# Gating of sequence 0 inside the last feed-forward pair, with the experts' first up products directly behind its last down product

## The chip, the cores and the metric

One core of a Trainium2 chip runs the whole program. The metric is the device time of one execution in microseconds (us); of several runs the median counts. The engines are TensorE (PE in the profile; PEld is its weight load), VectorE (DVE), ScalarE (ACT), GpSimd (POOL) and SyncE (SP, which only issues DMAs here). They run their own instruction streams and wait for one another by semaphores.

## What is computed

A small language model over 8 sequences of 512 tokens with 128 channels, in float32: a token layer (embedding, softmax attention, feed-forward of 512), a tower of 4 layers (causal linear attention by buckets, feed-forward), and a mixture of 8 experts. The experts get `h`, the token layer's output plus the tower's. With no sparsity, every expert works on every token, and the top two gate probabilities only scale the input:

```python
logits = jnp.einsum('btd,de->bte', x, Wg)
probs = jax.nn.softmax(logits, axis=-1)
top_p, _top_i = jax.lax.top_k(probs, K)
top_p = top_p / jnp.sum(top_p, axis=-1, keepdims=True)
b2_sum = jnp.sum(b2, axis=0)
out = jnp.zeros_like(x)
for i in range(K):
    w_in = x * top_p[..., i:i + 1]
    h = jax.nn.gelu(jnp.einsum('btd,edf->ebtf', w_in, W1) + b1[:, None, None, :], approximate=False)
    out = out + jnp.einsum('ebtf,efd->btd', h, W2) + b2_sum
```

Here `x` is the layer-normalised `h`, K is 2, and `out` is added to `h`.

## The kernel before, in words

The 8 sequences go through the token layer and the tower as 4 pairs (0 to 3); within a pair, s = 0 or 1 names the sequence, so that pair 3 holds sequences 6 and 7. Activations lie in SBUF with 128 tokens on the partitions, four tiles of them for a sequence, and are transposed by TensorE (four 128 x 128 products with the identity, L265) where channels must lie on the partitions. Every order is written out by hand: each engine has its own program, and `wait_ge` and `then_inc` on semaphores tie them together. PSUM has 8 banks of 512 columns. In the feed-forward of the tower, banks 0 and 1 (`TB`) take transposes, 2 to 5 (`ZB`) the up products, 6 and 7 (`YB`) the down products.

**Feed-forward of a pair** (`feed_forward`, L1432). Eight steps u = 0 to 7, four blocks of 128 hidden channels for each of two sequences. The up product of a block is three products (high and low parts of input and weight, L1413 to L1415, `ff_up`); ScalarE applies GELU (L1176) and the down product (L1443) sums into `YB`. Up products run two steps ahead. After the fourth down product of a sequence ScalarE adds the bias (`ff_bias`, L1142), TensorE transposes back (`ff_transposes`), and VectorE adds the result to `x` (the residual, L836) and raises `t_free` by a mark (L837). VectorE's `prepare` (L652) normalises the next pair's input.

**Gate of a sequence.** POOL adds `x` to `h_tok` (L550); VectorE takes the statistics (`gate_stats`, L846, L851); POOL normalises (`gate_norm`, L556 to L561) into `gx`; TensorE transposes it, ScalarE copies it (`gate_transposed`, L1163), TensorE forms the logits (L1430); VectorE takes the two largest and their gap (`gate_top`, L860, L862); POOL raises e to the gap (`gate_ratio`, L568, L569), VectorE inverts (L867), POOL scales the input (`gate_input`, L573); TensorE transposes it, ScalarE and VectorE split it into high and low parts (L1280, L1025). For sequences 1 to 7 this runs inside the experts' units of the sequence before, and the ratios come to all partitions by a DMA. For sequence 0 TensorE spreads the ratios with products (L1633) and ScalarE copies them (`ratios`, L1283). Of that, the part up to the logits lies in the last pair's feed-forward of the last layer, the rest behind it.

**Experts** (`experts`). For each sequence 32 units (8 experts, 4 blocks): an up product (L1641 to L1643), VectorE's product with the ratios (`second`, L1031), two GELUs on ScalarE (L1300, L1301), VectorE's sum of the two (L1050), and a down product (L1678 whole, or split in three with POOL's help, L589, L592). TensorE runs three units ahead. Unit 0 of sequence 0 waits for the split input and, in the program of before, for the residuals of both sequences of pair 3:

```python
            input_transposes(0, True)
            pe.wait_ge(d_start, (STARTS + 1) * 16)
            pe.wait_ge(moe_split, 2 * LAYERS)
            pe.wait_ge(x1_ready, 1)
            for s in range(2):
                pe.wait_ge(t_free[s], (1 + 2 * LAYERS) * PAIRS + 1)
            for u in range(lead):
                up(0, u)
            experts(0, first=True)
```

Of the kernel before, what the change touches and what calls it, by code (L numbers as in the profile page):

```python
# [7 lines left out]
P = 128  # L8
# [59 lines left out]
def build(nc, ids, emb, pos, consts, tok_w, tok_rows, attn_w, attn_bo, ffn_w, moe_up, moe_dn, moe_down, moe_c, out):  # L68
# [7 lines left out]
    with ctx:  # L76
# [108 lines left out]
        def bank(i):  # L185
# [9 lines left out]
        FIRST_GTB, FIRST_GLB = 1, 2  # L195
# [43 lines left out]
                             "out_ready"))  # L239

# [91 lines left out]
        def _(pool):  # L332
# [219 lines left out]
            def gate_norm(stp, b):  # L552

                hs = h_tok[:, seq(b), :]
                pool.wait_ge(gst_ready, b + 1)
                pool.tensor_tensor(st_nmean[0][:, :], st_mean[0], minus_t[:, :], ALU.mult)  # L556
                stp.done(pool.tensor_tensor(st_ve[0][:, :], st_var[0], eps_t[:, :], ALU.add))
                stp.done(pool.tensor_tensor(st_rs[0][:, :], st_ve[0][:, :], mhalf_t[:, :], ALU.pow))
                pool.tensor_tensor(st_nb[0][:, :], st_nmean[0][:, :], st_rs[0][:, :], ALU.mult)
                stp.done(pool.tensor_tensor(xs[:, :, :], hs, spread(st_rs[0]), ALU.mult))  # L560
                pool.tensor_tensor(gx[:, :, :], xs[:, :, :], spread(st_nb[0]), ALU.add).then_inc(gx_ready, 1)  # L561
# [9 lines left out]
            def gate_input(b):  # L571
                pool.wait_ge(p1_ready, b + 1)
                pool.tensor_tensor(xs[:, :, :], gx[:, :, :], spread(p1), ALU.mult).then_inc(xs_ready, 1)  # L573
# [40 lines left out]
            pool.wait_ge(nT_ps[0], (1 + 2 * LAYERS) * PAIRS)  # L614
# [15 lines left out]
        def _(dve):  # L630
# [237 lines left out]

            def layer_phases(layer, first=False, last=False):
# [52 lines left out]
                def ff_sum(stp, layer, pair, s):  # L922
                    dve.wait_ge(yT_ps[s], layer * PAIRS + pair + (PAIRS + 1))
                    residual(stp, s, pair, TB[s])
# [4 lines left out]
                def ff_residual(pair, s):  # L929
# [4 lines left out]
                    ff_sum(stp, layer, pair, s)  # L934
                    if not last:
                        ff_stats(stp, layer, pair, s)
                    stp.close()
# [83 lines left out]
            layer_phases(LAYERS - 1, last=True)  # L1021

            def input_lo(b):
                dve.wait_ge(x1_hi_ready, b + 1)
                dve.tensor_tensor(x1_lo[:, turn(b)], bank(GTB), x1_hi[:, turn(b)].bitcast(F32),  # L1025
                                  ALU.subtract).then_inc(x1_ready, 1)
# [36 lines left out]
            gate_share(0)  # L1063
            input_lo(0)
# [10 lines left out]
        def _(act):  # L1075
# [84 lines left out]

            def gate_transposed(b, src=GTB):
# [9 lines left out]
            def feed_forward(k, f, first=False, last=None, tok=False, layer=None):  # L1171

                for u in range(2 * J):
# [4 lines left out]
                    if tok and u in TOK_INPUT:  # L1178
# [11 lines left out]
                    if u == 6 and last == "gating":  # L1190
                        gate_transposed(0, FIRST_GTB)
                    if u == 7:
# [84 lines left out]

            def input_hi(b):
                act.wait_ge(xs_ps, b + 1)
                act.activation(x1_hi[:, turn(b)], bank(GTB), ACT.Copy).then_inc(x1_hi_ready, 1)  # L1280

            def ratios(b):
                act.activation(rb[:, turn(b)], bank(GLB), ACT.Copy).then_inc(rb_first, 1)  # L1283

# [28 lines left out]
            input_hi(0)  # L1313
            ratios(0)
# [8 lines left out]
        def _(pe):  # L1323
# [93 lines left out]
            def ff_transposes(f, s):  # L1417
                pe.wait_ge(yT_ready[s], f + 1)
                transposes(pe, TB[s], lambda t: yT[s][:, t * P:(t + 1) * P]).then_inc(yT_ps[s], 1)
# [3 lines left out]
            def gate_transposes(b, dst=GTB):  # L1423
                pe.wait_ge(gx_ready, b + 1)
                transposes(pe, dst, lambda t: gx[:, t, :]).then_inc(gxT_ps, 1)
# [7 lines left out]

            def feed_forward(k, f, first=False, last=None):

                for u in range(2 * J):
# [15 lines left out]
                    if u == 5:  # L1452
                        if last is None:
                            pe.wait_ge(h_split[0], f + 2)
                        elif last == "attention":
                            pe.wait_ge(hT_ready[0], k + 2)
                        else:
                            pe.wait_ge(t_free[0], k + 1)
# [21 lines left out]
            def layer_phases(layer, first=False, last=False):  # L1480
# [137 lines left out]
                if last:  # L1618
                    pe.wait_ge(t_free[1], layer * (2 * PAIRS) + 3 * PAIRS)
                    ff_transposes(layer * PAIRS + (2 * PAIRS - 1), 1)  # L1620
# [5 lines left out]

            def input_transposes(b, first=False):

                pe.wait_ge(xs_ready, b + 1)
                ins = transposes(pe, GTB, lambda t: xs[:, t, :])  # L1630
                if first:
                    for t in range(T):
                        ins = pe.matmul(bank(GLB)[:, t * P:(t + 1) * P], ratio[:, t:t + 1].broadcast_to([P, P]), ident,  # L1633
                                        start=True, stop=True)
                ins.then_inc(xs_ps, 1)
# [134 lines left out]
```

## Time and profile before

| | us |
|---|---|
| median of 3 runs (1101.18 to 1103.98) | 1102.91 |
| the profiled execution | 1102.86 |
| its span, first to last instruction | 1100.9 |

| engine | busy us | share | instructions |
|---|---|---|---|
| TensorE | 1040.8 | 95% | 5416 |
| TensorE weight load | 753.4 | 68% | 5416 |
| VectorE | 776.7 | 71% | 2288 |
| ScalarE | 742.1 | 67% | 1345 |
| POOL | 681.9 | 62% | 1000 |

The token layer takes about the first 200 us, the tower the time to about 683, the experts the rest. The granted TensorE clock, as a mean over the span, is 0.988 of full speed. Busy shares are means over stages with different limits; what a change in one stage is worth is read from that stage. A product's record on TensorE overlaps the next one's, so the distance between two starts, not the length of a record, is what it takes in a full stream.

### The profile page before, as it was taken

The numbers are of one execution on the slowest core, as the hardware profiler recorded it, in microseconds if no ns is written. First come the engines' busy times: TensorE is split into PE (matmuls) and PEld (weight loads), VectorE is DVE, ScalarE is ACT, GpSimd is POOL, SyncE is SP. The second block draws the span as 40 slices with busy tenths as digits, with TensorE's granted clock in tenths as the row PEclk, the third lists the DMA queues.
The fourth block names the chain that finished last, engine by engine and source line by source line (L and its number), as shares of the span: only waits on it lengthen the run. The fifth ranks groups of instructions, "written<-read, shape, count | busy, mean of one in ns | idle before, by whom it ended". The sixth has DMA issues, their size and how long they took to land.

```text
span 1100.9 us, 19579 instructions
## 1 busy us (share of the span) xinstructions
PE 1040.8 (95%) x5416; PEld 753.4 (68%) x5416; DVE 776.7 (71%) x2288; ACT 742.1 (67%) x1345; POOL 681.9 (62%) x1000
## 2 busy tenths in 40 slices
PE   5999988799999999899989998999999999999998
PEld 3767655686668766786668765676666767676765
DVE  2576589776557844676557732788888888888886
ACT  2555647465567555675557554788988889898886
POOL 7733367876238642776248713496868778786856
PEclk9999998799999999999999999899999999999999
DMA  4200000001000000001000000000000000000000
GB/s 132 73 1 1 1 0 20 1 0 42 0 21 1 13 29 15 5 0 41 0 20 1 1 0 1 1 10 11 10 10 10 10 13 6 19 10 10 10 11 10
DMA packets 14030, 15.58 MB, mean 14 GB/s; under 512 B 5152, under 2 KB 10144, under 8 KB 13856
## 3 DMA queue, kind: packets, MB, share of 16 engines
q1 hardware_dynamic: 12960, 12.93, 4.0%
q0 software_dynamic: 1024, 2.10, 0.7%
q8 instruction: 21, 0.34, 0.1%
q14 instruction: 25, 0.20, 0.1%
HBM read 12.91 MB, written 2.11 MB: 14 GB/s over the span
## 4 chain that ended last, share of the span: by engine, by line
PE 42%; issue 18%; POOL 14%; ACT 13%; DVE 12%; POOLq 1%; DVEq 0%; DMA 0%; ACTq 0%
ACT pr L1301 6%; PE ps L1443 6%; PE ps L265 5%; PE ps L1678 5%; ACT ps L1300 4%; POOL cm L480 4%; DVE hT L1031 3%; PE ps L1498 3%; POOL rstd L342 2%; PE ps L1531 2%; PE ps L1541 2%; PE ps L1515 2%; PE ps L1413 2%; PE ps L1415 2%; PE ps L1414 2%
## 5 line engine op out<-in xcount | busy, mean ns | idle before, releaser
L1300 ACT ACTIVATE ps<-ps,c_moe 128x512 f32<-128x512 f32 x256 | 168.6, 659 | 45.2 <-DVE hT L1031 44.8
L1031 DVE TENSOR_TENSOR hT<-ps,rb 128x512 f32<-128x512 f32 x256 | 174.3, 681 | 14.5 <-PE ps L1643 13.7
L1301 ACT ACTIVATE pr<-hT,c_moe 128x512 f32<-128x512 f32 x256 | 183.6, 717 | 0.0
L1443 PE MATMUL ps<-g,w_f 128*128 128x512 f32 x320 | 163.8, 593 | 0.6
L1641 PE MATMUL ps<-x_hi,w_up_hi 128*128 (+1 forms) x256 | 149.2, 583 | 3.8 <-DVE kT L1050 2.2
L480 POOL TENSOR_TENSOR cm<-cm 128x136 f32<-128x136 f32 x192 | 90.6, 472 | 49.1 <-DVE cm L889 36.6
L1176 ACT ACTIVATE g<-ps,b_all 128x512 f32<-128x512 f32 x128 | 85.9, 688 | 51.9 <-PE ps L1415 51.7
L340 POOL TENSOR_TENSOR st_nmean<-st_mv,minus_t 128x4 f32<-128x4 f32 x80 | 16.0, 200 | 165.3 <-DVE st_mv L647 165.3
L836 DVE TENSOR_TENSOR x<-ps,x 128x512 f32 (+1 forms) x64 | 44.2, 691 | 91.1 <-PE ps L265 72.1
L1413 PE MATMUL ps<-x_hi,w_hi 128*128 128x512 f32 x160 | 101.7, 636 | 1.7 <-DVE x_lo L664 1.7
L1050 DVE TENSOR_TENSOR qT<-ps,pr 128x512 f32<-128x512 f32 x128 | 88.0, 688 | 20.1 <-ACT pr L1301 18.7
L1643 PE MATMUL ps<-x_hi,w_up_lo 128*128 (+1 forms) x256 | 101.6, 397 | 0.0
L1050 DVE TENSOR_TENSOR kT<-ps,pr 128x512 f32<-128x512 f32 x128 | 87.9, 686 | 18.6 <-ACT pr L1301 18.1
L1642 PE MATMUL ps<-x_lo,w_up_hi 128*128 (+1 forms) x256 | 100.8, 394 | 0.0
L592 POOL TENSOR_TENSOR hid_lo<-qT,hid_hi 128x512 fp32r<-128x512 f32 x72 | 92.9, 1290 | 4.7
L589 POOL TENSOR_TENSOR hid_hi<-qT,one_t 128x512 fp32r<-128x512 f32 x56 | 58.4, 1042 | 46.7 <-DVE qT L1050 46.7
L1678 PE MATMUL ps<-kT,w_down 128*128 128x512 f32 x144 | 74.1, 596 | 1.1 <-ACT yT L1287 1.0
L1641 PEld LDWEIGHTS ps<-x_hi,w_up_hi 128*128 128x128 f32 x256 | 48.7, 190 | 38.4 <-issue 33.1
L592 POOL TENSOR_TENSOR hid_lo<-kT,hid_hi 128x512 fp32r<-128x512 f32 x56 | 72.5, 1295 | 2.8
L1642 PEld LDWEIGHTS ps<-x_lo,w_up_hi 128*128 128x128 f32 x256 | 48.9, 191 | 31.5 <-issue 26.7
L1443 PEld LDWEIGHTS ps<-g,w_f 128*128 128x128 f32 x320 | 59.2, 188 | 15.4 <-ACT g L1176 2.3
L265 PEld LDWEIGHTS ps<-con,n 128*128 128x128 f32 x352 | 42.4, 143 | 39.0 <-issue 36.8
(159 smaller groups left out, 2573.3 us busy)
## 6 DMA issues: line engine op xcount, KB each, us to landing
w_f<-ffn_w SPq DMA_DIRECT2D x5, 515.5 KB, 3.3
w_up<-moe_up SPq DMA_DIRECT2D x4, 512.0 KB, 3.9
out<-h_tok SPq DMA_DIRECT2D x8, 256.0 KB, 2.3
rb<-ratio_rows SPq DMA_DIRECT2D x7, 256.0 KB, 5.0
w_la<-attn_w SPq DMA_DIRECT2D x4, 257.0 KB, 2.7
w_dn<-moe_dn SPq DMA_DIRECT2D x4, 256.0 KB, 4.7
w_down<-moe_down SPq DMA_DIRECT2D x1, 1024.0 KB, 10.3
x<-emb,idx POOLq DMA_INDIRECT x32, 2.6
```

The costliest lines, as they stand in the source:

```text
L480: ins = pool.tensor_tensor(cm[s][:, u, 0:CW], cm[s][:, u - 1, 0:CW], cm[s][:, u, 0:CW], ALU.add)
L592: pool.tensor_tensor(hid_lo[HB[i]][:, :], src, hid_hi[HB[i]][:, :].bitcast(F32), ALU.subtract).then_inc(hid_split, 1)
L1031: dve.tensor_tensor(z2[u % 2][:, :], bank(MZB[u % 4]), rb[:, turn(b)], ALU.mult).then_inc(mz2_ready, 1)
L1050: dve.tensor_tensor(hid[u % 4][:, :], bank(MZB[u % 4]), g2[u % 2][:, :], ALU.add).then_inc(mh_ready, 1)
L1300: act.activation(bank(MZB[u % 4]), bank(MZB[u % 4]), ACT.Gelu, bias=b1)
L1301: act.activation(g2[u % 2][:, :], z2[u % 2][:, :], ACT.Gelu, bias=b1).then_inc(mg_ready, 1)
L1413: pe.matmul(dst, w1_hi[:, w], h_hi[s], start=True, stop=False)
L1443: ins = pe.matmul(bank(YB[s]), w_f[:, FF + j * P:FF + (j + 1) * P], g[u % 4][:, :], start=(j == 0), stop=(j == J - 1))
L1641: pe.matmul(dst, w_up_hi[:, w], x1_hi[:, turn(b)], start=True, stop=False)
L1642: pe.matmul(dst, w_up_hi[:, w], x1_lo[:, turn(b)], start=False, stop=False)
L1643: pe.matmul(dst, w_up_lo[:, w], x1_hi[:, turn(b)], start=False, stop=True).then_inc(mz_ps, 1)
L1678: ins = pe.matmul(bank(MYB), w_down[:, w:w + P], hid[u % 4][:, :], start=(u == 0), stop=(u == E * J - 1))
```

## The change

In the last layer the gate of sequence 0 moves ahead. POOL's sum waits only for pair 0's residual, and the normalised input goes to `aff[0]`, no longer to `n[0]` (`gx_of`). VectorE takes the statistics between pairs 1 and 2, whose loop is written out for that. In pair 3 TensorE transposes the gate's input at the head and forms the logits in step 1, both in bank 0; in step 4 it spreads the ratios (bank 0) and transposes the scaled input (bank 1); sequence 6's transposes go from step 5 to step 6, into bank 1, behind the input's low part. ScalarE's copies come after steps 0, 5 and 6. Behind pair 3's last down product come the experts' up products 0 and 1, then sequence 7's transposes (bank 4), then up product 2; sequence 7's residual lies on VectorE inside the experts' unit 0.

```diff
-        FIRST_GTB, FIRST_GLB = 1, 2
+        FIRST_GTB, FIRST_XTB, LAST_YTB = 0, 1, 4
...
+        def gx_of(b):
+            return aff[0] if type(b) is int and b == 0 else gx
...
             pool.wait_ge(t_free[0], 2 * LAYERS * PAIRS + 2)
-            pool.wait_ge(nT_ps[0], (1 + 2 * LAYERS) * PAIRS)
...
                 def ff(pair, first_pair=False, last_pair=False):
-                    if not (last and last_pair):
+                    gating = last and last_pair
+                    if not gating:
                         prepare(pair, ff_k(pair))
-                    else:
-                        gate_stats(0)
                     if not first_pair:
                         ff_residual(pair - 1, 1)
+                    if gating:
+                        gate_top(0, FIRST_GTB)
+                        gate_share(0)
+                        input_lo(0, FIRST_XTB)
                     if not last_pair:
                         ff_split(pair + 1, 0)
-                    ff_residual(pair, 0)
+                    ff_residual(pair, 0, FIRST_XTB if gating else None)
...
                 ff(0, first_pair=True)
-                with dve.Fori(1, PAIRS - 1) as pair:
-                    ff(pair)
+                if last:
+                    ff(1)
+                    gate_stats(0)
+                    ff(2)
+                else:
+                    with dve.Fori(1, PAIRS - 1) as pair:
+                        ff(pair)
                 ff(PAIRS - 1, last_pair=True)
-                if last:
-                    gate_top(0, FIRST_GLB)
-                    ff_residual(PAIRS - 1, 1)
...
+                    if first and u == 0:
+                        ff_residual(PAIRS - 1, 1, LAST_YTB)
...
+                    if u == 0 and last == "gating":
+                        gate_transposed(0, FIRST_GTB)
                     if u == 1 and not first:
                         ff_bias(f - 1, 1)
-                    if u == 5:
+                    if last == "gating":
+                        if u == 4:
+                            ff_bias(f, 0)
+                        if u == 5:
+                            input_hi(0, FIRST_XTB)
+                        if u == 6:
+                            ratios()
+                    elif u == 5:
...
+            def first_ratios():
+
+                pe.wait_ge(gden_ready, 1)
+                for t in range(T):
+                    pe.matmul(bank(FIRST_GTB)[:, t * P:(t + 1) * P], ratio[:, t:t + 1].broadcast_to([P, P]), ident,
+                              start=True, stop=True)
+
             def feed_forward(k, f, first=False, last=None):
 
+                if last == "gating":
+                    pe.wait_ge(t_free[0], k + 1)
+                    gate_transposes(0, FIRST_GTB)
...
-                    if last == "gating" and u == 4:
-                        pe.wait_ge(t_free[1], k + 1)
-                        gate_transposes(0, FIRST_GTB)
-                    if last == "gating" and u == 6:
-                        logits(0, FIRST_GLB)
+                    if last == "gating":
+                        if u == 1:
+                            logits(0, FIRST_GTB)
+                        if u == 4:
+                            pe.wait_ge(t_free[1], k + 1)
+                            first_ratios()
+                            input_transposes(0, FIRST_XTB)
+                        if u == 6:
+                            pe.wait_ge(x1_ready, 1)
+                            ff_transposes(f, 0, FIRST_XTB)
...
-            input_transposes(0, True)
             pe.wait_ge(d_start, (STARTS + 1) * 16)
             pe.wait_ge(moe_split, 2 * LAYERS)
-            pe.wait_ge(x1_ready, 1)
-            for s in range(2):
-                pe.wait_ge(t_free[s], (1 + 2 * LAYERS) * PAIRS + 1)
-            for u in range(lead):
-                up(0, u)
+            pe.wait_ge(rb_first, 1)
+            up(0, 0)
+            pe.wait_ge(t_free[0], (1 + 2 * LAYERS) * PAIRS + 1)
+            up(0, 1)
+            ff_transposes((1 + LAYERS) * PAIRS - 1, 1, LAST_YTB)
+            up(0, 2)
             experts(0, first=True)
```

TensorE at the hand-over, from pair 3's seventh down product to the experts' first up product, before (g2, g3 are the GELU results of steps 6 and 7, yT1 is sequence 7's result, nrm0 the scaled input, nrm1 the gate's transposed input):

```order
L1443 MATMUL ps<-g2,w_f 128x512 [waits g_ready]
L1430 MATMUL ps<-c_moe,nrm1 128x8 [waits gxT_ready]
L1430 MATMUL ps<-c_moe,nrm1 128x8 x3
L1443 MATMUL ps<-g3,w_f 128x512 [waits g_ready]
L265 MATMUL ps<-con,yT1 128x128 [waits yT_ready_1,t_free_1]
L265 MATMUL ps<-con,yT1 128x128 x3
L265 MATMUL ps<-con,nrm0 128x128 [waits xs_ready]
L265 MATMUL ps<-con,nrm0 128x128 x3
L1633 MATMUL ps<-con,ratio 128x128 x4
L1641 MATMUL ps<-x1_hi,w_up_hi 128x512 [waits t_free_0,x1_ready,t_free_1,moe_split,d_start]
L1642 MATMUL ps<-x1_lo,w_up_hi 128x512
L1643 MATMUL ps<-x1_hi,w_up_lo 128x512
```

And in the change, from the same down product on:

```order
L1471 MATMUL ps<-g2,w_f 128x512 [waits g_ready]
L268 MATMUL ps<-con,yT0 128x128 [waits yT_ready_0,x1_ready]
L268 MATMUL ps<-con,yT0 128x128 x3
L1471 MATMUL ps<-g3,w_f 128x512 [waits g_ready]
L1659 MATMUL ps<-x1_hi,w_up_hi 128x512 [waits rb_first,moe_split,d_start]
L1660 MATMUL ps<-x1_lo,w_up_hi 128x512
L1661 MATMUL ps<-x1_hi,w_up_lo 128x512
L1659 MATMUL ps<-x1_hi,w_up_hi 128x512 [waits t_free_0]
L1660 MATMUL ps<-x1_lo,w_up_hi 128x512
L1661 MATMUL ps<-x1_hi,w_up_lo 128x512
L268 MATMUL ps<-con,yT1 128x128 [waits yT_ready_1]
L268 MATMUL ps<-con,yT1 128x128 x3
```

The logits, the scaled input's transposes and the ratio products are gone from here; sequence 6's transposes (yT0) stand here and wait for the input's low part; the up product waits for the copied ratios alone, and sequence 7's transposes come after two up products.

What has left that place stands on TensorE in step 4 of pair 3, behind the fifth down product (g0):

```order
L1471 MATMUL ps<-g0,w_f 128x512 [waits g_ready]
L1456 MATMUL ps<-con,ratio 128x128 [waits gden_ready,t_free_1]
L1456 MATMUL ps<-con,ratio 128x128 x3
L268 MATMUL ps<-con,nrm0 128x128 [waits xs_ready]
L268 MATMUL ps<-con,nrm0 128x128 x3
L1426 MATMUL ps<-x1_hi,w1_hi 128x512
L1427 MATMUL ps<-x1_lo,w1_hi 128x512
L1428 MATMUL ps<-x1_hi,w1_lo 128x512
L1471 MATMUL ps<-g1,w_f 128x512 [waits g_ready]
```

Ratio products and input transposes wait there for POOL; three more down products are queued behind them.

VectorE at the hand-over, before, from the gate's gap on:

```order
L862 TENSOR_TENSOR gap<-top 128x4 [waits dve_steps_mg]
L836 TENSOR_TENSOR x<-ps,x 128x512 [waits yT_ps_1]
L837 MEMSET mark1 128x1 [waits dve_steps_end]
L867 RECIPROCAL p1<-gden 128x4 [waits gden_ready]
L1025 TENSOR_TENSOR x1_lo<-ps,x1_hi 128x512 [waits x1_hi_ready]
L1031 TENSOR_TENSOR hT0<-ps,rb 128x512 [waits mz_ps,rb_first]
L1031 TENSOR_TENSOR hT1<-ps,rb 128x512 [waits mz_ps]
L1050 TENSOR_TENSOR kT0<-ps,pr10 128x512 [waits mg_ready]
```

And in the change, from the same row:

```order
L864 TENSOR_TENSOR gap<-top 128x4 [waits dve_steps_mg]
L869 RECIPROCAL p1<-gden 128x4 [waits gden_ready]
L873 TENSOR_TENSOR x1_lo<-ps,x1_hi 128x512 [waits x1_hi_ready]
L838 TENSOR_TENSOR x<-ps,x 128x512 [waits yT_ps_0]
L839 MEMSET mark0 128x1 [waits dve_steps_end]
L1039 TENSOR_TENSOR hT0<-ps,rb 128x512 [waits mz_ps,rb_first]
L1039 TENSOR_TENSOR hT1<-ps,rb 128x512 [waits mz_ps]
L838 TENSOR_TENSOR x<-ps,x 128x512 [waits yT_ps_1]
L839 MEMSET mark1 128x1 [waits dve_steps_end]
L1060 TENSOR_TENSOR kT0<-ps,pr10 128x512 [waits mg_ready]
```

Sequence 7's residual (waits yT_ps_1) has moved from ahead of the reciprocal to behind the second product with the ratios.

## Rows read from the trace of the kernel before

**Rows 1.** Stretches of the kernel; the first line names the columns.
```profile
core 0: us, PE busy (x) PEld busy (x) DVE busy (x) ACT busy (x) POOL busy (x), PEclk, DMA share, GB/s
640.00:660.00 20.00, 20.00 (x79) 12.71 (x77) 8.67 (x25) 11.26 (x19) 0.00 (x0) 1.00 0.00 0
...
682.74:690.81 8.07, 3.46 (x17) 2.98 (x17) 1.55 (x4) 1.77 (x3) 3.24 (x4) 0.66 0.00 0
690.81:695.40 4.59, 4.59 (x11) 3.62 (x12) 2.19 (x4) 2.14 (x4) 0.00 (x0) 0.50 0.01 2
...
702.00:800.00 98.00, 96.78 (x382) 67.74 (x380) 84.90 (x162) 85.35 (x141) 75.09 (x69) 1.00 0.03 9
```

**Rows 2.** Chain of waits at the hand-over: start us, us, what.
```profile
685.27 1.05 POOL nrm L573
...
686.36 1.11 PE ps L265 x4
687.48 1.71 PE ps L1633 x8
```

**Rows 3.** Timeline of TensorE, last pair: start us, us, engine, line, operation.
```profile
670.01 1.02 PE L1443 MATMUL ps<-g,w_f 128*128 128x512 f32 x2
...
671.33 0.40 PE L1415 MATMUL ps<-x_hi,w_lo 128*128 128x512 f32 x1
...
676.67 1.02 PE L1443 MATMUL ps<-g,w_f 128*128 128x512 f32 x2
...
679.53 0.60 PE L265 MATMUL ps<-con,yT 128*128 128x128 f32 x4
679.97 1.02 PE L1443 MATMUL ps<-g,w_f 128*128 128x512 f32 x2
680.83 0.95 PE L1430 MATMUL ps<-c_moe,nrm 128*128 128x8 f32 x8
681.64 1.10 PE L1443 MATMUL ps<-g,w_f 128*128 128x512 f32 x2
```

**Rows 4.** Timeline of all engines at the start of the experts.
```profile
684.28 0.69 DVE L836 TENSOR_TENSOR x<-ps,x 128x512 f32<-128x512 f32 x1 [1.87 <-PE ps L265]
...
691.80 0.63 PE L1643 MATMUL ps<-x_hi,w_up_lo 128*128 128x512 f32 x1
...
692.54 0.69 DVE L1031 TENSOR_TENSOR hT<-ps,rb 128x512 f32<-128x512 f32 x1 [1.94 <-PE ps L1643]
...
694.59 0.69 DVE L1050 TENSOR_TENSOR kT<-ps,pr 128x512 f32<-128x512 f32 x1 [0.15 <-ACT pr L1301]
...
700.37 1.12 PE L1678 MATMUL ps<-qT,w_down 128*128 128x512 f32 x2 [0.56 <-DVE qT L1050]
```

**Rows 5.** Timeline of the gate's chain; last, one line's instructions, ns min/median/max.
```profile
655.16 2.16 DVE L652 TENSOR_SCALAR n<-x,rstd,nbias 128x128 f32 x8
...
661.34 0.14 PEld L265 LDWEIGHTS ps<-con,n 128*128 128x128 f32 x1 [0.24 <-issue]
...
669.34 0.29 DVE L846 BATCH_NORM_STATS2 st<-h_tok 128x6 f32<-128x128 f32 x1
...
670.70 0.20 POOL L556 TENSOR_TENSOR st_nmean<-st_mv,minus_t 128x4 f32<-128x4 f32 x1 [6.91 <-DVE st_mv L851]
...
673.49 1.04 POOL L561 TENSOR_TENSOR n<-nrm,st_nb 128x512 f32<-128x512 f32 x1
...
682.25 0.17 DVE L862 TENSOR_TENSOR gap<-top 128x4 f32<-128x4 f32 x1
...
L652 DVE TENSOR_SCALAR aff<-nrm,st_rs,st_nb x64: 312/338/1348, 52.3 to 192.8; 128x128 f32<-128x128 f32 x64
```

**Rows 6.** Timeline of ScalarE in the last pair.
```profile
678.16 0.60 ACT L1163 ACTIVATE nrm<-ps 128x512 f32<-128x512 f32 x1 [0.61 <-PE ps L265]
678.88 0.69 ACT L1176 ACTIVATE g<-ps,b_all 128x512 f32<-128x512 f32 x1
```

**Rows 7.** Stretches, columns as in rows 1: a stop in the token stage.
```profile
160.00:162.00 2.00, 0.16 (x1) 0.16 (x2) 1.97 (x7) 0.00 (x0) 0.68 (x1) 1.00 0.00 0
```

More of the change, by code:

```diff
@@ L867, in gate_share, with input_lo @@
                 dve.reciprocal(p1[:, :], gden[:, :]).then_inc(p1_ready, 1)
+            def input_lo(b, src=GTB):
+                dve.wait_ge(x1_hi_ready, b + 1)
+                dve.tensor_tensor(x1_lo[:, turn(b)], bank(src), x1_hi[:, turn(b)].bitcast(F32),
+                                  ALU.subtract).then_inc(x1_ready, 1)
             def layer_phases(layer, first=False, last=False):
@@ L920, in ff_steps, with ff_sum, ff_residual @@
                     return Steps(dve, dve_steps["lf"], done * DVE_STEPS["lf"], DVE_STEPS["lf"])
-                def ff_sum(stp, layer, pair, s):
+                def ff_sum(stp, layer, pair, s, src=None):
                     dve.wait_ge(yT_ps[s], layer * PAIRS + pair + (PAIRS + 1))
-                    residual(stp, s, pair, TB[s])
+                    residual(stp, s, pair, TB[s] if src is None else src)
                 def ff_stats(stp, layer, pair, s):
                     x_stats(stp, s, pair, layer * (2 * PAIRS) + pair + 2 * PAIRS)
-                def ff_residual(pair, s):
+                def ff_residual(pair, s, src=None):
                     if last:
@@ L933, in ff_residual @@
                         stp = ff_steps(layer, pair, s)
-                    ff_sum(stp, layer, pair, s)
+                    ff_sum(stp, layer, pair, s, src)
                     if not last:
@@ L1020, in _ @@
                 layer_phases(layer)
[L1021 to L1026, printed above, removed]
+            ff_residual = layer_phases(LAYERS - 1, last=True)
             def second(b, u):
@@ L1159, in next_affine, with input_hi, ratios @@
                     ff_affine(k + 1, s)
+            def input_hi(b, src=GTB):
+                act.wait_ge(xs_ps, b + 1)
+                act.activation(x1_hi[:, turn(b)], bank(src), ACT.Copy).then_inc(x1_hi_ready, 1)
+            def ratios():
+                act.wait_ge(xs_ps, 1)
+                act.activation(rb[:, turn(0)], bank(FIRST_GTB), ACT.Copy).then_inc(rb_first, 1)
             def gate_transposed(b, src=GTB):
@@ L1184, in feed_forward @@
                             prepare(k, 0, s)
+                    if u == 0 and last == "gating":
+                        gate_transposed(0, FIRST_GTB)
                     if u == 1 and not first:
                         ff_bias(f - 1, 1)
-                    if u == 5:
+                    if last == "gating":
[6 more added lines that the diff above has]
+                    elif u == 5:
                         next_affine(k, 0, last, layer)
                         ff_bias(f, 0)
-                    if u == 6 and last == "gating":
-                        gate_transposed(0, FIRST_GTB)
-                    if u == 7:
+                    elif u == 7:
                         next_affine(k, 1, last, layer)
@@ L1275, in _ @@
             layer_phases(LAYERS - 1, last=True)
[L1278 to L1283, printed above, removed]
             def out_bias(b):
@@ L1312, in _ @@
             act.wait_ge(setup_dve, 3)
-            input_hi(0)
-            ratios(0)
             experts(0, first=True)
@@ L1415, in ff_up, with ff_transposes @@
                 pe.matmul(dst, w1_lo[:, w], h_hi[s], start=False, stop=True).then_inc(z_ps, 1)
-            def ff_transposes(f, s):
+            def ff_transposes(f, s, dst=None):
                 pe.wait_ge(yT_ready[s], f + 1)
-                transposes(pe, TB[s], lambda t: yT[s][:, t * P:(t + 1) * P]).then_inc(yT_ps[s], 1)
+                transposes(pe, TB[s] if dst is None else dst, lambda t: yT[s][:, t * P:(t + 1) * P]).then_inc(yT_ps[s], 1)
             ff_lead = 2
@@ L1424, in gate_transposes @@
                 pe.wait_ge(gx_ready, b + 1)
-                transposes(pe, dst, lambda t: gx[:, t, :]).then_inc(gxT_ps, 1)
+                transposes(pe, dst, lambda t: gx_of(b)[:, t, :]).then_inc(gxT_ps, 1)
             def logits(b, dst=GLB):
@@ L1451, in feed_forward @@
                         norm_transposes(k + 1, 0, k + 1)
-                    if u == 5:
+                    if u == 5 and last != "gating":
                         if last is None:
                             pe.wait_ge(h_split[0], f + 2)
-                        elif last == "attention":
+                        else:
                             pe.wait_ge(hT_ready[0], k + 2)
-                        else:
-                            pe.wait_ge(t_free[0], k + 1)
                         ff_transposes(f, 0)
@@ L1617, in layer_phases @@
                 ff(PAIRS - 1, last="gating" if last else "attention")
-                if last:
-                    pe.wait_ge(t_free[1], layer * (2 * PAIRS) + 3 * PAIRS)
-                    ff_transposes(layer * PAIRS + (2 * PAIRS - 1), 1)
             layer_phases(0, first=True)
@@ L1625, in _ @@
             layer_phases(LAYERS - 1, last=True)
[L1627 to L1635, printed above, removed]
             def up(b, u):
```

10 lines of the change are left out of this document (6 added, 4 removed).

## Prediction

> **What bounds the kernel now.** I read the table of stretches first [rows 1], then the chain of waits across the hand-over [rows 2], then TensorE's own timeline in the last feed-forward pair [rows 3]. In the stretches, look at the first number (TensorE busy) against the length, and at the granted clock. TensorE is busy 20.00 of 20.00 us in the last layer's feed-forward and 96.78 of 98.00 us once the experts run: both are bound by TensorE. Between them lies a hole. From 682.74, the end of the last down product, to 690.81, the first up product of the experts, TensorE does 3.46 us of work in 8.07 us, and the clock falls: 0.66 in the hole, 0.50 for 4.59 us after it, so one of its two levels, 1.2 GHz. The chain shows what fills the hole: the gate's ratio on POOL, the scaled input on POOL (685.27), four transposes (1.11 us at the low clock), and the ratio products (1.71 us at the low clock) [rows 2]. All of it belongs to sequence 0, whose tower was finished long before.
>
> **The reference point.** The first instruction of the experts that the rest hangs on is VectorE's first product with the ratios, at 692.54 [rows 4]. I work out when it starts in the changed kernel. From the profiled execution's 1102.86 us (span 1100.9; the median of the runs shown, 1102.91, is 0.05 higher) the difference then comes off.
>
> **TensorE in the last pair.** Starts on its timeline [rows 3] give the price of each piece in a full stream: transposes 0.44 (679.53 to 679.97), a down product 0.86 (679.97 to 680.83), logits 0.81 (680.83 to 681.64). A down product shows 1.02 but gives up its slot after 0.86, so a record is 0.16 longer than its slot; from a down product's start to the end of the up product behind it are 1.72 (670.01 to 671.33 + 0.40), which leaves 0.70 for the up product's slot.
> - The gate's transposes move from the fifth place to the pair's head and the logits from the seventh to the second; sequence 6's transposes slip one place. Nothing is added: 0. Everything between shifts by 0.44, then by 0.44 + 0.81 = 1.25.
> - Added: the input's transposes, 0.44 at full clock, and the ratio products. The latter have no row at full clock: half of 1.71 is 0.86 [rows 2]. Bounds: the logits, as many passes with as many weight loads, 0.81 from below; half of what the record shows, with 0.1 on top, 0.96 from above. I take 0.86, as it is the same instruction.
> - Sum: the last down product starts at 681.64 + 0.44 + 0.86 = 682.94. The experts' first up product is next in the queue and ends at 682.94 + 1.72 = 684.66. Before, it ended at 691.80 + 0.63 = 692.43 and VectorE followed 0.11 later [rows 4]. So the product starts at 684.77 instead of 692.54: **7.77 us earlier**. This holds the hole, the low clock in it and in the first up product.
>
> **Do the other engines deliver in time?** Each wait that the change adds on TensorE, with its cover:
> - The head of the pair waits for the gate's input. POOL's sum of x and h_tok can run once the first pair is finished; POOL has nothing from 640 to 660 [rows 1]. VectorE's statistics now stand between the second and third pair; from their first row to POOL's start are 1.36 (669.34 to 670.70), and from there to the gate's input 3.83 (673.49 + 1.04) [rows 5]. If VectorE starts at 655.16, the input is ready at 660.4; TensorE asks at 670.01 - 0.70 = 669.3. Cover 9 us: 0.
> - The same 1.36 us push VectorE's normalisation for the last pair, from 655.16 to 656.52; its first half (four of eight in 2.16) ends at 657.6. TensorE asks for it at 661.34 [rows 5]: 0. POOL now runs beside it, which it did not before. The trace shows what that can cost: the same VectorE instruction has a median of 338 ns and once 1348 [rows 5]. The Trainium skill, "SBUF — State Buffer", "SBUF: two separate sides", says that VectorE in a two-port mode and GpSimd take one port pair in turn, each for a whole instruction, the other fully blocked. The 1348 agrees with that. From the rows alone, the worst is all 3.83 us of POOL's work ahead of the first half, which then ends at 661.4, 0.1 late. So 1095.2 by the usual length and 1095.3 by whole instructions blocked; I take 0 and keep 0.1 as a bound.
> - ScalarE's copy of the gate's transposes now stands between the first two activations. It waits for transposes at the pair's head (about 669.3 to 669.9) and holds the second activation until 671.2, which TensorE wants at 670.01 + 0.44 + 1.56 = 672.0: 0.
> - The logits now start at 670.01 + 1.56 + 0.44 + 0.86 + 0.44 = 673.3 and end 0.95 later at 674.26. The gap row started 0.47 after them before (682.25 against 681.78) and the scaled input was finished 4.07 after that row's start (685.27 + 1.05) [rows 2, 3, 5]: at the latest 678.8, less if the reciprocal no longer stands behind a residual as it did. TensorE wants the ratio at 676.67 + 1.25 + 0.86 = 678.78 (it is 1.05 ahead of the input) and the input at 679.64: cover 0.8 to 2, so 0.
> - ScalarE must then do, from the end of those transposes: input copy 0.60, activation 0.69, ratio copy 0.60, activation 0.69, 2.58 in all [rows 6]. TensorE needs the last of them after 0.44 + 0.70 + 0.86 + 0.86 + 0.44 - 0.60 = 2.70. **This is the tightest place**: 0.1 to spare. I take 0; bounds 0 and +0.3 (four hand-overs of 0.1 less the spare).
> - The second up product waits for sequence 6's residual. Its transposes end at 683.1; 0.69 and a mark later it is 683.95, and the product's slot is 684.50: 0.
>
> **After the reference point.** Sequence 7's transposes and residual now lie among the experts' first units. On TensorE they take a slot of 0.44 while it runs ahead of VectorE: 0. On VectorE the residual (0.69) [rows 4] stands behind the second ratio product, from about 686.15 to 686.85, while the row that follows waited for ScalarE before, 2.05 after the reference (692.54 to 694.59), which is now 686.82. Only the mark shows: +0.15. Bounds 0 and 0.75 (all of it). TensorE's wait of 0.56 for VectorE at 700.37 shows that the first units hang on this chain and not on TensorE's low clock, so nothing more is gained there, and nothing lost.
>
> **Sum:** -7.77 + 0.15 = -7.62, or 1102.86 - 7.62 = **1095.2 us**. Bounds: best -7.82, worst -7.77 + 0.10 + 0.30 + 0.75 + 0.10 = -6.52, so 1095.0 to 1096.3. The runs of before lie 1.7 below to 1.1 above their median; the case's own range is 1093.3 to 1097.4. A measurement of this kernel can tell about 0.3%, 3.3 us.
>
> **Rivals.**
> 1. *The gate's chain is late.* Two POOL powers and four hand-overs now end 0.8 to 2 us before TensorE asks. If they come 4 us later than worked out, it stands 2 to 3.2 us in mid-pair: about 1097.8. For: no row shows this chain in a full feed-forward. Against: POOL has nothing else there.
> 2. *The low clock comes back.* TensorE's short stops in the first units (as the 0.56 at 700.37) bring the clock down as the hole did. The low stretch of before, 682.74 to 695.40, held 3.46 + 4.59 us of work [rows 1]; half of that, 4.0, to half of the whole stretch, 6.3, is given back: about 1100.4, no change. Against: a stretch with 0.16 us of work in 2.00 kept the clock at 1.00 [rows 7].
> 3. *The hole moves into the pair, and the kernel is slower.* One mechanism: TensorE now stands in mid-pair, behind the fifth down product, on VectorE and POOL, with three down products queued behind that wait. If the wait is as long as the one that took the clock down before (the last down product's end to the input's transposes, 682.74 to 686.36, 3.6 us), the rest up to the reference point, 5.9 us of slots, runs at half rate: 3.6 + 5.9 = 9.5 lost against 7.6 gained, 1104.7. It decides from a wait of 1.7 us with a fallen clock. Against: the cover above; the chain would have to end over 4 us later than its upper bound.
>
> **Numbers.** Forecast 0.85, rival 1 0.07, rival 2 0.05, rival 3 0.03. Faster by over 0.3%: 0.85 + 0.07 = 0.92; within: 0.05; slower: 0.03. The range, 1093.2 to 1097.8, is the forecast's own and the nearer half of rival 1; left out are rivals 2 and 3 and the far half, 0.115 together, and a scatter of the forecast's own.
>
> **What would show it.** Right: the experts' first up product some 7.4 us earlier and at once behind the last down product; granted clock 1.00 from 680 to 700; the last pair 1.3 us longer; no wait over 0.3 us on TensorE in it; residual of sequence 7 on VectorE between the second ratio product and the first sum. Wrong: TensorE idle ahead of the ratio products (rival 1, or 3 if the clock falls), ahead of the sixth to eighth down product (ScalarE), or a clock under 1.00 after 684 (rival 2). A total that does not follow an early start would mean that the first units are bound elsewhere than on VectorE.

## The result, and the profile after

Five executions of the changed kernel took 1095.37 to 1097.58 us, median 1097.39; five of the kernel before 1101.18 to 1103.98, median 1102.91. The ratio is 0.9954, 95% interval 0.9942 to 0.9966: 3.7 to 6.4 us less. The forecast was 7.7 less, outside that interval; 0.9954 of 1102.91 is 1097.84, just beyond the upper end of the range (1097.8). The profiled execution took 1095.37 (span 1093.6), 0.2 from the forecast; the other four took 1097.3 to 1097.6. So the first question is why executions of one kernel differ by 2 us.

TensorE in the last pair and at the hand-over, from the profiled execution's timeline (start us, us, engine, line, operation):

```profile
669.77 0.60 PE L268 MATMUL ps<-con,aff 128*128 128x128 f32 x4
...
673.76 0.96 PE L1443 MATMUL ps<-c_moe,nrm 128*128 128x8 f32 x8
...
679.33 1.05 PE L1456 MATMUL ps<-con,ratio 128*128 128x128 f32 x8
680.22 0.60 PE L268 MATMUL ps<-con,nrm 128*128 128x128 f32 x4
...
683.52 1.02 PE L1471 MATMUL ps<-g,w_f 128*128 128x512 f32 x2
683.98 0.79 PE L1659 MATMUL ps<-x_hi,w_up_hi 128*128 128x512 f32 x1
684.61 0.39 PE L1660 MATMUL ps<-x_lo,w_up_hi 128*128 128x512 f32 x1
684.84 0.39 PE L1661 MATMUL ps<-x_hi,w_up_lo 128*128 128x512 f32 x1
```

No row of TensorE from 669 to 688 us has a bracket, which would be a wait. The experts' first up product follows the last down product at once; before, 8.07 us with 3.46 of work lay between [rows 1]. Stretches of the same execution (PE busy, PEld, DVE, ACT, POOL, then the granted clock):

```profile
682.74:690.81 8.07, 7.53 (x32) 4.76 (x30) 5.90 (x13) 5.56 (x10) 2.59 (x3) 1.00 0.00 1
690.81:695.40 4.59, 3.99 (x13) 2.34 (x14) 4.38 (x15) 3.09 (x6) 4.08 (x7) 1.00 0.00 0
702.00:800.00 98.00, 96.81 (x383) 67.73 (x382) 85.13 (x163) 85.03 (x141) 75.33 (x73) 1.00 0.04 10
```

The hole is full and the clock is 1.00 where it was 0.66 and 0.50; the steady part is as it was [rows 1]. The gate's chain on VectorE and POOL, ScalarE's last activation of the pair, and the first unit of the experts:

```profile
656.80 2.11 DVE L654 TENSOR_SCALAR n<-x,rstd,nbias 128x128 f32<-128x128 f32 x8
659.88 1.04 POOL L564 TENSOR_TENSOR aff<-nrm,st_nb 128x512 f32<-128x512 f32 x1
675.18 0.16 DVE L864 TENSOR_TENSOR gap<-top 128x4 f32<-128x4 f32 x1
676.52 0.20 POOL L572 TENSOR_TENSOR gden<-ratio,one_t 128x4 f32<-128x4 f32 x1
677.01 1.04 POOL L576 TENSOR_TENSOR nrm<-aff,p 128x512 f32<-128x512 f32 x1 [0.29 <-DVE p L869]
...
682.40 0.70 ACT L1192 ACTIVATE g<-ps,b_all 128x512 f32<-128x512 f32 x1
...
685.34 1.31 DVE L1039 TENSOR_TENSOR hT<-ps,rb 128x512 f32<-128x512 f32 x2 [0.80 <-PE ps L1661]
686.57 0.68 DVE L838 TENSOR_TENSOR x<-ps,x 128x512 f32<-128x512 f32 x1
687.45 0.69 DVE L1060 TENSOR_TENSOR kT<-ps,pr 128x512 f32<-128x512 f32 x1
```

The gate's input is ready at 660.92 and asked for at 669.77; the ratio at 676.72, asked for at 679.33; the scaled input at 678.05, asked for at 680.22. The reference point, VectorE's first product with the ratios, is at 685.34.

### The profile page after: what moved, and what is told of

Read it like the earlier page. It is cut to its first block, busy times and chain, and to the rows that moved or that the text cites. A ratio compares the mean times of both kernels' runs of the same rounds, so it can differ in the third digit from the quotient of the medians.

```text
span 1093.6 us, 19526 instructions
## 1 busy us (share of the span) xinstructions
PE 1037.5 (95%) x5416; PEld 750.9 (69%) x5416; DVE 776.3 (71%) x2288; ACT 741.6 (68%) x1345; POOL 682.3 (62%) x1000
## 3 DMA queue, kind: packets, MB, share of 16 engines
HBM read 12.91 MB, written 2.11 MB: 14 GB/s over the span
## 4 chain that ended last, share of the span: by engine, by line
PE 44%; issue 17%; POOL 13%; ACT 12%; DVE 11%; POOLq 1%; DMA 0%; DVEq 0%; ACTq 0%
PE ps L1471 6%; ACT pr L1316 6%; PE ps L268 5%; PE ps L1696 5%; POOL cm L483 4%; ACT ps L1315 4%; DVE hT L1039 3%; PE ps L1529 3%; POOL rstd L345 2%; PE ps L1562 2%; PE ps L1659 2%; PE ps L1572 2%; PE ps L1546 2%; PE ps L1426 2%; PE ps L1428 2%
```

## The experiments

Two theories stood at first. A: the 2 us differ between executions of one kernel, in a place that the change doesn't touch. B: they are a wait in the changed part that most executions have.

**The two kernels again.** No edit.

> The changed kernel once more. Its profiled execution took 1095.37 us, 0.2 from the forecast, but the other four 1097.3 to 1097.6; the kernel before had one of 1101.18 and the others 1102.9 to 1104.0. Theory A (the 2 us differ between executions of one kernel, in a place the change does not touch): a profile of an execution near 1097.4 shows the same rows as the first profile from the gate's transposes to the eighth unit of the experts, within 0.2 us, and the 2 us lie elsewhere; the median stays 1097.0 to 1097.6. Theory B (in most executions a wait of about 2 us stands in the changed part): such a profile shows a wait of 1.5 to 2 us on TensorE between 669 and 700 us.

> The kernel before, unchanged, as a second profile and as the spread of the comparison. Theory A: ratio 1.000 within 0.002, executions at two levels some 2 us apart, and the trace of one level differs from the other in the same place as in the changed kernel. Theory B: one level only, 1102.5 to 1104, and no place outside the hand-over where two profiles differ by over 1 us.

Measured: six executions of the changed kernel, 1094.60 to 1095.51 (four) and 1097.43, 1097.59; ratio 0.9939 (0.9923 to 0.9954). Its profile is the one at 1097.43, and from 680 to 700 us it reads like the profile after, clock 1.00. The 2 us lie near the start. First a stretch of this execution (columns as above):

```profile
22.00:24.00 2.00, 2.00 (x4) 0.80 (x3) 0.00 (x0) 0.69 (x1) 1.58 (x3) 0.50 1.02 312
```

Its TensorE timeline there, and that of the profile after:

```profile
21.15 3.67 PE L1346 MATMUL ps<-hT,w_tok 128*128 128x512 f32 x4 [0.69 <-ACT hT L1089]
24.65 1.06 PE L1351 MATMUL ps<-w_tok,hT 128*128 128x128 f32 x8
```

```profile
20.89 1.99 PE L1346 MATMUL ps<-hT,w_tok 128*128 128x512 f32 x4 [0.69 <-ACT hT L1089]
22.71 1.05 PE L1351 MATMUL ps<-w_tok,hT 128*128 128x128 f32 x8
```

The products of 128x512 take 3.67 us instead of 1.99, at 1.2 GHz, and the next row starts 1.94 later: 1.68 of it are these products, 0.26 was there when they began. TensorE had stood for 1.38 and 0.69 us just before, in both. That is theory A for the changed kernel, and the place is code that both kernels share. That the other executions near 1097.4 lost their time there too is read from their times; only this one was profiled.

The kernel before held a second surprise. Its ratio to itself was 1.0005 (0.9995 to 1.0015), its executions 1100.69 to 1104.25; the profile fell on one at 1100.96, and there the clock stays at 1.00 through the whole hole. Two later profiles, again without an edit:

> The kernel before, for one more profile: two profiles of it stand at 1102.86 (clock 0.50 behind the hole) and 1100.96 (1.00 throughout). Theory A: an execution over 1103 shows the clock falling earlier in the hole than 686 us or, as the changed kernel does in some, near 20 us as well; one near 1101 shows neither.

> As the one before it: where in the trace the time of this execution differs from that of the profile at 1100.96. Theory A: by 0 to 3.4 us at the hand-over and by 0 or 1.95 near 20 us, and nowhere else by over 0.5.

They took 1101.67 and 1104.35. Stretches of the three new profiles, at 1100.96, 1101.67 and 1104.35: the hole, in the last one moved by its late start, and there the start too:

```profile
682.74:690.81 8.07, 3.46 (x22) 2.80 (x22) 1.68 (x5) 1.77 (x3) 3.34 (x4) 1.00 0.00 0
```

```profile
682.74:690.81 8.07, 3.50 (x19) 2.83 (x20) 1.55 (x4) 1.76 (x3) 3.20 (x4) 0.80 0.00 0
```

```profile
20.00:24.00 4.00, 3.31 (x8) 1.52 (x7) 0.00 (x0) 1.28 (x2) 3.16 (x4) 0.62 0.83 235
685.10:693.20 8.10, 3.48 (x19) 2.75 (x19) 1.56 (x4) 1.77 (x3) 3.37 (x4) 0.80 0.00 0
```

TensorE is busy for the same 3.5 us in 8.1 (in these three stretches that takes in the start of the first up products), and there are three granted clocks: 0.66 [rows 1], 0.80 twice, 1.00. From the logits' row to VectorE's first product with the ratios it is:

| execution of the kernel before | logits | first ratio product | between | clock near 21 us |
|---|---|---|---|---|
| 1100.96 | 680.93 | 690.69 | 9.76 | 1.00 |
| 1101.67 | 680.78 | 691.38 | 10.60 | 1.00 |
| 1104.35 | 683.31 | 694.00 | 10.69 | 0.62 |
| 1102.86 (the one predicted from) | 680.83 | 692.54 | 11.71 | 1.00 |

So the clock in the hole costs 0, 0.8, 0.9 or 1.95 us, and the fall near the start another 2 us, in the kernel before too. Of the two ways that the expectation named for a time over 1103, it was the start's.

**The hole filled.** 19 products of 128x128 are put into TensorE's waits at the hand-over of the kernel before; nothing else changes.

```diff
                 if last:
+                    fill(3, 3)
                     pe.wait_ge(t_free[1], layer * (2 * PAIRS) + 3 * PAIRS)
...
+            fill(9, 3)
             input_transposes(0, True)
+            fill(7, 3)
```

Here `fill(n, b)` issues n products of `ident` with itself into bank b, and nobody reads them.

> The kernel before, with 19 products of 128x128 (0.21 us each at full clock) put into TensorE's waits at the hand-over (3, 9 and 7, in waits of 0.87, 2.12 and 1.63 us), so that it never stands over 0.6 us. Theory A (the clock falls in that hole in some executions and not in others, and costs 1.8 us where it does): granted clock 1.00 from 680 to 700, first ratio product at about 690.7 as in the second profile of before; executions at 1100.9, and at 1102.8 only where the clock falls near 20 us; none at 1104; median 1101 to 1102.9. Rival B (the levels have another cause and the clock only follows): executions at 1104 as before, median 1101.6 to 1103 with the same spread.

Measured: 1101.01, all eleven executions between 1100.44 and 1101.41, against 1100.79 to 1104.37 for the kernel before beside it; ratio 0.9987 (0.9978 to 0.9996). One stretch of its profile:

```profile
680.00:700.00 20.00, 18.08 (x97) 13.17 (x96) 11.32 (x34) 9.16 (x15) 8.49 (x12) 1.00 0.00 1
```

The length from logits to ratio product is 9.76, as in the best of the four above. Work that nobody needs makes the kernel no slower, and no execution takes over 1101.41 any more: theory A, and rival B falls. None of the eleven shows the time of the start's fall either, though their start has no fill. Why is left open, and so the times alone don't tell how much of this is the hole's; for the profiled execution the clock of 1.00 and the 9.76 do.

**The start filled**, in both kernels.

```diff
             for s in range(2):
+                fill((7, 5)[s], 7)
                 token_T(0, s)
+                fill(2, 7)
                 token_kq(0, s)
```

> The changed kernel, with 16 products of 128x128 put into TensorE's waits in the first 21 us (7, 2, 5 and 2). Theory A (the executions at 1097.4 have the clock at 0.50 near 21 to 25 us): one level only, at or under 1095.4. The first four products, 3.78 us where the same four take 1.98 later, may come to full speed too, which would give up to 1.8 more: 1093.6 to 1095.4. Rival B: two levels 2 us apart stay.

> The kernel before, with the 16 products in the first 21 us alone; the hole at the hand-over stays. Theory A (the clock falls in that hole in some executions): the levels of before stay, all about 2.0 us lower: 1099.0 without the fall, up to 1102.3 with it, so a spread of 2 us or more, while the version with the hole filled and the changed kernel with its start filled spread over 1.0 and 1.2. Theory C (the spread of before comes from the clock near 20 us alone, as in the changed kernel): one level at 1099.0 to 1099.4.

The changed kernel: 1093.78, all five between 1093.38 and 1094.54, ratio 0.9926 (0.9913 to 0.9940). There is one level, and it is lower still:

```profile
11.70 1.98 PE L1350 MATMUL ps<-hT,w_tok 128*128 128x512 f32 x4 [0.24 <-ACT hT L1089]
...
18.44 1.98 PE L1350 MATMUL ps<-hT,w_tok 128*128 128x512 f32 x4 [0.24 <-ACT hT L1089]
```

The first products, 3.44 to 3.78 us in every profile without the fill, take 1.98 too. The kernel before: 1101.04, 1099.64 to 1101.40, ratio 0.9985 (0.9976 to 0.9994). The upper end of 1102.3 was not reached; nine of the eleven lie above 1100.5. The profiled one, at 1100.74, shows a clock of 0.75 from 684 to 688 us and 10.89 from logits to ratio product. So the hole's fall is still there once the start's is gone, 1.1 in this execution (10.89 less 9.76): C falls. Without it this execution would be at 1099.6, where the two fastest are; that the other eight above 1100.5 lost their 1 us or more in the hole too is read from their times. The start's fill gives the changed kernel 2.0 (1095.37 to 1093.38, the profiled executions); in the kernel before, 1.1 of that shows between the medians (1102.12 to 1101.04).

**The hand-over undone.** The gate stays in the pair; the order behind the last down product is the old one.

```diff
-            pe.wait_ge(rb_first, 1)
-            up(0, 0)
-            pe.wait_ge(t_free[0], (1 + 2 * LAYERS) * PAIRS + 1)
-            up(0, 1)
             ff_transposes((1 + LAYERS) * PAIRS - 1, 1, LAST_YTB)
-            up(0, 2)
+            pe.wait_ge(rb_first, 1)
+            for s in range(2):
+                pe.wait_ge(t_free[s], (1 + 2 * LAYERS) * PAIRS + 1)
+            for u in range(lead):
+                up(0, u)
...
+            ff_residual(PAIRS - 1, 1, LAST_YTB)
             dve.wait_ge(rb_first, 1)
             second(0, 0)
...
-                    if first and u == 0:
-                        ff_residual(PAIRS - 1, 1, LAST_YTB)
```

> The gate stays in the last pair, but sequence 7's transposes stand ahead of all three up products again, both residuals are waited for, and VectorE adds sequence 7 ahead of the first product with the ratios. From the rows of the changed kernel: last down product to 684.54, ScalarE's bias to 685.3, transposes to 685.9, residual and mark to 686.7, so the first up product at 686.8 instead of 683.98 and the first ratio product at about 687.7 instead of 685.34; the residual's 0.15 inside the first unit comes back. Theory A: 2.2 us slower than the changed kernel (1099.6), clock 1.00 throughout since the stop is 2.2 us with 0.4 of work. If such a stop takes the clock down: 4 to 5 us slower, with 0.50 in the stretch behind it.

Measured: 1098.15 against 1095.39 for the changed kernel beside it, 2.8 slower; ratio to before 0.9969 (0.9957 to 0.9980). Again there are two groups, seven executions at 1097.4 to 1098.4 and three at 1100.1. That is half a us more than expected: the first up product came 3.5 us after the last down product's start (682.63 to 686.15) where 3.3 had been worked out, and the first product with the ratios 1.06 after that (687.21) for 0.9. The clock fell for a while, which theory A had ruled out for a stop of this size. Stretches of its profile:

```profile
684.00:688.00 4.00, 2.48 (x11) 1.91 (x12) 1.44 (x3) 0.39 (x2) 1.29 (x1) 0.90 0.00 0
688.00:692.00 4.00, 4.00 (x12) 2.85 (x11) 3.20 (x6) 3.83 (x7) 0.71 (x1) 0.67 0.01 2
```

This fall came while TensorE ran ahead of VectorE and cost about 0.1: from the first product with the ratios to the last matmul are 404.20 us, against 404.13 in the profile after. So the 2.8 are the order's and not the clock's: from the last down product to the first product with the ratios are 4.58 us for 1.82. Of the gain between executions without a fall, 1100.96 to 1095.37, the new order at the hand-over is about half, the gate's place in the pair the other.

**The gate made late**, by powers that nobody needs on POOL, ahead of the ratio; `[:2]` here, `[:6]` in the other.

```diff
                 pool.wait_ge(gap_ready, b + 1)
...
+                if type(b) is int and b == 0:
+                    for late in (st_nmean[1], st_ve[1], st_rs[1], st_nb[1], gden, p1)[:2]:
+                        pool.tensor_tensor(late[:, :], e_t[:, :], gap[:, :], ALU.pow)
                 stp.done(pool.tensor_tensor(ratio[:, :], e_t[:, :], gap[:, :], ALU.pow))
```

> The changed kernel with two more powers of 128x4 on POOL ahead of the ratio (1.02 each, so the scaled input is ready at 680.1 instead of 678.05; TensorE asks at 680.22, and for the ratio, then ready at 678.8, at 679.33). My theory (the gate's chain has 2 us of cover): the same as the changed kernel within 0.2 us, 1095.4 and 1097.4. Rival 1 of the prediction (the chain is what ends last): up to 2 us slower.

> The changed kernel with six more powers on POOL ahead of the ratio: the scaled input is ready at about 684.2, 4.0 us after TensorE asks. My theory (a wait costs its length beyond the cover of 2.2, as long as the clock stays): 4.0 us slower, 1099.4 and 1101.4, with a wait of 3.5 us ahead of the ratio products. Rival 3 of the prediction (such a stop takes the clock down for what follows): up to 5.9 more in executions in which it falls, so up to 1105.3, and a granted clock of 0.50 behind the stop.

Two powers cost nothing: 1094.97, 1095.12, 1095.68 and 1097.69. Six: 1100.14, eleven executions from 1098.49 to 1101.51. Stretches of the one with six, and its TensorE timeline:

```profile
680.00:684.00 4.00, 0.80 (x7) 0.83 (x8) 0.18 (x1) 0.00 (x0) 3.63 (x5) 1.00 0.00 0
684.00:688.00 4.00, 3.89 (x19) 2.48 (x19) 0.71 (x2) 2.24 (x4) 0.38 (x1) 1.00 0.00 0
```

```profile
683.20 1.13 PE L1459 MATMUL ps<-con,ratio 128*128 128x128 f32 x8 [3.24 <-POOL gden L575]
684.44 0.66 PE L268 MATMUL ps<-con,nrm 128*128 128x128 f32 x4
```

The gate's transposes, ahead of the delay, are 0.47 later than in the profile after, from earlier stages; the scaled input's transposes are 4.22 later: 3.8 for 4.0 expected. The clock stays at 1.00 behind a stop of 3.24 us, and no execution lies above 1097.6 + 4.0. So the cover is real, and beyond it a wait costs its length; the fall that rival 3 needed did not come in this profile.

**The head of the first layer filled.** Every profile shows a low clock there as well.

```diff
                     pe.wait_ge(v_ready[s], layer * PAIRS + pair + 1)
+                    if first and type(pair) is int:
+                        fill((16, 16)[s], (GB[0], KVB[0])[s])
```

> The changed kernel with its start filled and, besides, 32 products of 128x128 in TensorE's two waits of 5 us at the head of the first layer, where every profile shows 0.50 to 0.66 between 188 and 205 us. If that low clock costs time: the contexts (2.15 where others take 1.1, twice) and the 3 to 4 us of work behind them come to full speed, 1 to 3 us faster than with the start filled, 1091 to 1093, and clock 1.00 from 185 to 205. If VectorE, busy 16.8 of 20 us there, sets the time: within 0.5 us of 1093.8.

> The changed kernel with its start filled and the 32 products in the two waits at the head of the first layer only (the version before repeated 16 of them in each of the three later pairs, 3.4 us each on the path, so its time said nothing of the head). Its trace showed the contexts at 1.19 instead of 2.15 and VectorE's first reciprocal no earlier (0.2 later). If VectorE sets the time there, as that suggests: within 0.4 us of the version with the start filled alone (1093.8). If the low clock costs time there: 1 to 3 us faster, 1091 to 1093.

The first of the two had another condition, `if first and not later`, and so issued 16 of the products in each of the three later pairs: 1103.89 (ratio 1.0010, 1.0001 to 1.0019), so its time says nothing of the head. The second: 1093.68, ratio 0.9918 (0.9902 to 0.9934), the same as with the start filled alone. One row of the profile after, and one of this kernel:

```profile
184.00:204.00 20.00, 9.87 (x59) 8.21 (x59) 17.09 (x70) 7.36 (x17) 15.06 (x35) 0.59 0.00 1
```

```profile
184.00:204.00 20.00, 15.21 (x131) 13.68 (x129) 17.54 (x64) 8.02 (x18) 15.06 (x34) 0.91 0.01 2
```

The clock goes from 0.59 to 0.91 (the same stretch with the start filled alone reads 0.57), and the time doesn't move: VectorE is busy 17 of 20 us there, and TensorE waits for it at either clock.

## Why the prediction was off

**What the change does came out as worked out.** Up to 620 us the profile after runs 0.46 later than that of before (620.56 against 620.10 for the same up product), for reasons ahead of the change. With that taken off:
- The last down product starts at 683.06; forecast 682.94. The ratio products' slot at full clock, for which only bounds stood, is 0.89 (679.33 to 680.22), inside 0.81 to 0.96.
- The reference point is at 684.88; forecast 684.77. Against 692.54 it is 7.66 earlier for 7.77.
- The gate's chain has 2.2 and 2.6 us of cover where 0.8 to 2 was forecast. Two more powers at no cost, and 3.8 us for six, bear it out; rival 1 fell.
- ScalarE at its tightest place ends the last activation at 683.10, 0.4 before TensorE takes it: the 0 held, not the 0.3.
- VectorE's normalisation took 2.11, not more than the 2.16 of before [rows 5], so the 0.1 kept for a lock between VectorE and POOL was not needed. But the lock was hardly put to the test: POOL's work beside it was on 128x4 elements, and its first row of 128x512 began at 658.75, 0.16 before VectorE's end. Nor is the 1348 ns a single case, as "once" has it. In the kernel before, four of these instructions usually take 1.1 us, but over 2 us where they start beside one of POOL's instructions of 128x512 in the token layer. One of those places:

```profile
124.33 2.12 DVE L652 TENSOR_SCALAR aff<-nrm,st_rs,st_nb 128x128 f32<-128x128 f32 x4
124.32 1.28 POOL L352 TENSOR_TENSOR x<-aff,rows 128x512 f32<-128x512 f32 x1
```

- Sequence 7's residual costs 0.06, not 0.15: from first ratio product to first sum 2.11 instead of 2.05. From that sum to the last matmul it is 402.02 instead of 402.23 us. That 0.2 is a gain that I had not seen, and its cause was not sought.

**The step that failed is the sum's base, "this holds the hole, the low clock in it and in the first up product".** It took the low clock of the one profiled execution as a property of the kernel. The clock in that hole falls in some executions, at different points of it, and in others not at all. Of the 7.77 us, 1.95 are the fall's (11.71 less 9.76), and the kernel before loses them only at times; 5.7 belong to the order of the work: 690.69 less 0.10 (how much later that profile stands at 620 us) to 684.88. Between executions without any fall it is 1100.96 to 1095.37, 5.6 us; so is the kernel with its hole filled, 1101.01, to 1095.4. The forecast of 7.7 compared a kernel before that had lost most with a kernel after that lost nothing. That the two profiled executions, 1102.86 and 1095.37, do lie 7.5 apart is luck: the profile of before had the hole's largest fall, and neither had the start's.

**The second miss is the scatter.** "The runs of before lie 1.7 below to 1.1 above their median" was put into the range as noise. In the profiles it is the clock, in two places: the hole, which the change removes, and the start, which it doesn't touch and which costs about 1.95 us. By their times, four of the first five executions of the changed kernel had the start's fall, and two of the next six. The sum put it at nothing, as the execution that it starts from has none, and so the median of 1097.39 is the forecast of 1095.2 with this fall on top. A forecast that took the place into account would have had two values, 1095.3 and 1097.3. Which falls the five executions of before had is not known, but for the profiled one.

The Trainium skill, "TensorE: Matmul & The Clock Gate", "Part 1: The HAM clock gate", says that the gate judges activity on a count of its own, which a kernel's start doesn't reset, so that the moment of a change shifts from one execution to the next. The four profiles of the kernel before agree: with TensorE busy for 3.5 us of 8.1 they were granted 0.66, 0.80, 0.80 and 1.00; and in both profiles with the start's fall the first rise came late (the eight products behind the first four took 1.91 and 1.92 us, in the others 1.05 to 1.76). That it is this count which decides was not tried; no run here can set it.

Rival 2, the low clock in the first units, came in neither profile of the changed kernel (1.00 from 680 to 700 us in both), but in that of the old order behind the last down product (0.67 from 688 to 692), where it cost about 0.1 and not the 4.0 us or more that the rival had. Rival 3 was worked out with a certain fall behind a long stop; a stop of 3.24 us had none.

What stays open: what makes the start's fall come in some executions, and why it showed in none of eleven with the hole filled.

The best version is the changed kernel with its start filled, 1093.78; filling the head as well makes no difference.

## What to carry to other kernels

A stop of TensorE of several us can cost two amounts: its length, which every execution has, and the clock behind it, which some have. Price them apart, and read the spread of the runs before calling it noise: here levels some 2 us apart were a state of the clock, and a place that the change doesn't touch carried one of them into the result. Where such a stop can't be removed, products that nobody reads can keep the clock up; in these runs they cost nothing in waits that they did not outlast, and gained something only where the next stage waited for TensorE.

## What the hardware showed that was not expected

- The granted clock reads 1.00 from 0 to 15 us in every profile, though TensorE's first products of 128x512 take 3.44 to 3.78 us there and 1.98 to 2.17 when products were issued ahead of them. At the start the duration of a known instruction tells the clock, the column does not.
- A stop with 1.88 us of work in 4.00 left the clock at 1.00 (the execution at 1100.96, 684 to 688), and in one with 2.48 in 4.00 it fell (the hand-over undone, 0.90 and then 0.67).
- The longest wait alone doesn't tell. In the hole of the kernel before TensorE's waits are 0.87, 2.12 and 1.63 us, and the clock fell in three of four profiles; the wait of 3.24 us behind six powers on POOL had no fall.
- 0.59 or 0.91 over 20 us made no difference to the time where VectorE sets it.
